# A graph layer by one-hot matrix products: one-hots interleaved by two, the row's turn at the step's end, the bias in the rows

## The chip, the cores and the metric

The kernel runs on one core of a Trainium2 chip. The metric is device time in microseconds (us) of one launch, the median of several runs. The core has five engines that run beside each other and meet only at semaphores: TensorE (matrix products; PE in the profile, its weight loads PEld), VectorE (DVE), ScalarE (ACT), GpSimd (POOL) and SyncE (SP), which here only issues transfers.

## What is computed

x has 6250 rows of 256 numbers, and there are 200,000 edges (src, dst), sorted by dst. The first layer is

```python
xt = einsum('ni,oi->no', layernorm(x), W) + b
out = segment_sum(xt[src], dst)             # a sum over the edges of each node
x = x + out / (deg + 1)[:, None]            # deg: number of edges of each node
```

The second layer (not changed) normalises the new x, takes h = x @ W_gat (256 to 16), runs attention over 131,072 other edges, and sends every node through four small expert networks. The first layer must therefore also hand over the new rows normalised and turned (columns on the partitions), and h.

## The kernel before

**Setup (up to about 150 us).** The 6250 rows form 49 tiles of 128. For tile t TensorE turns the normalised tile (`turn_row`), ScalarE copies it out of PSUM, and TensorE multiplies it by W (`through_W`, two f32 products that accumulate, line 914). ScalarE (`high`, line 715) and VectorE (`low`, line 1212) store the result as two f16 parts in X16, which stays in SBUF. TensorE may run up to four tiles ahead of `low` (four PSUM banks). Between the tiles VectorE does other work: statistics of the next seven tiles (`row_stats`), and packing and sorting of the second layer's edges. The bias b is not in the rows: each node's mean gets b times deg/(deg+1) later.

**First layer (about 169 to 1047 us).** It is a loop over *steps*, one for each tile of destination nodes (50 steps here, as their number is made even). A step holds 64 groups of edges. For each group VectorE makes two one-hot matrices from the edges' keys (`one_hots`, lines 1338 and 1340): Sl has a one at the source node's low 7 bits, OHC at its high part and window. One group after another, TensorE multiplies Sl by OHC (`build`, line 951), which gives a count matrix C, and ScalarE copies it out as f16 (`evacuate`, line 746). In the next step TensorE multiplies C by the rows X16 (`dense`, lines 959 and 960), which sums the rows of all edges of each node.

The step is written out by hand as 16 rounds, k = 0 to 15. A round has one pair of VectorE instructions that make four groups (Sl 128x512, OHC 128x392), one `build` of four matrix products with 98 columns each, one `evacuate`, and `dense` for three of the 49 tiles, two products each (four tiles in round 15). Both one-hots keep their four groups innermost: Sl is [node, 4], OHC [key, 4], in f16. The product of one group reads every fourth element, so its step through memory is 8 bytes, in the weights as in the moving operand. VectorE may be four rounds ahead of `build` (RING), and `build` two ahead of `evacuate`.

Between the rounds stands the work on the finished tile of nodes, n = q, in a step q. VectorE (`ready_node`): round 4 adds the sums (`add_sums`), 5 to 7 make 1/(deg+1) and the new row xnew (line 1361), 8 adds the bias (line 1364), 9 and 10 take statistics, 11 and 12 look at the experts' weights, 13 (`normalise`) waits for ScalarE's square root (line 752, behind `evacuate` of round 9) and writes xnb. TensorE turns xnb in round 11 (`turn_xn`), turns the fetched edge rows in round 12 (`turn_edges`), and multiplies the turned tile by W_gat in round 14 (`h_product`, line 981). ScalarE copies both results out in rounds 12 (`keep_xT`) and 15 (`keep_h`).

GpSimd runs one body for each step: it fetches the next step's edge rows with an indirect DMA (`fetch`, line 638), then stores the turned tile of one step before as two f16 parts in AG (`keep`, lines 627 and 628) and h in H (line 630). Which tile that is it reads from a small register row in SBUF, `latch`, which is shifted one place a step. `keep_xT` waits until GpSimd has kept the tile before (`kept`).

Of the kernel before, what the change touches and what calls it, by code (L numbers as in the profile page):

```python
# [95 lines left out]
def gnn_moe(nc, x, src, dst, W, b, W_gat, att_src, att_dst, b_gat, ln_g, ln_b, W1, b1, W2, b2, edges, out):  # L96
# [25 lines left out]
    FIN = 10  # L122
# [7 lines left out]
    with ExitStack() as ctx:  # L130
# [56 lines left out]
        OHC = sb("OHC", [P, RING, KW, CPS], F16, g1)  # L187
        Sl = sb("Sl", [P, RING, P, CPS], F16, g1)
        iota_four = sb("iota_four", [P, P, CPS], F16, g1)
        iota_key = sb("iota_key", [P, KW, CPS], F16, g1)  # L190
# [15 lines left out]
        latch = sb("latch", [1, 4], I32, g1)  # L206
        tiles = sb("tiles", [1, NT], I32, g1)
        tri = sb("tri", [P, P], F32, g1)
        ones_col = sb("ones_col", [P, CK], F32, g1)
        inv = sb("inv", [P, 1], F32, g1)  # L210
# [17 lines left out]
        xTs = Sl[:, :, :, :].rearrange("p a b c -> p (a b c)").bitcast(F32)[:, 0:2 * D].rearrange("p (k d) -> p k d", d=D)  # L228
# [264 lines left out]
        def _(sp):  # L493

            sp.dma_start(W_sb[:, :, :], W.rearrange("(a p) i -> p a i", p=P)).then_inc(w_in, 16)
            sp.wait_ge(pads_set, 2)
# [6 lines left out]
            for b_ in range(NT // BT):  # L503
# [12 lines left out]
                if b_ == 1:  # L516
# [3 lines left out]
                    sp.dma_start(b_bc[:, :], bcast(flat(b), D)).then_inc(small_loaded, 16)  # L520
# [73 lines left out]
        def _(pool):  # L594
# [8 lines left out]
            nc.gpsimd.iota(iota_key[:, :, :], [[1, NHB], [RADIX, WN], [0, CPS]], base=0, channel_multiplier=0, allow_small_or_imprecise_dtypes=True)  # L603
            nc.gpsimd.iota(iota_four[:, :, :], [[1, P], [0, CPS]], base=0, channel_multiplier=0, allow_small_or_imprecise_dtypes=True)
# [4 lines left out]
            nc.gpsimd.memset(ones_col[:, :], 1.0)  # L609
            nc.gpsimd.iota(iota_lo[:, :], [[1, LO]], base=0, channel_multiplier=0,  # L610
# [10 lines left out]
            def keep(n):  # L621
# [8 lines left out]
                return nc.gpsimd.tensor_copy(H[:, ds(tile, 1), :].rearrange("p a n -> p (a n)"), hst[:, :])  # L630

            def fetch(q):

                pool.wait_ge(eb_turned, q + 1)
                pool.sem_inc(pool_pace, 1)
                keeps.link(nc.gpsimd.tensor_scalar(row_idx[:, :], row_at[:, :], float(ALLROWS), None, ALU.min))
                pool.sem_inc(pool_pace, 1)
                pool.indirect_dma_start(eb[0:CK, :], None, etab, bass.IndirectOffsetOnAxis(ap=row_idx[:, 0:1], axis=0)).then_inc(erows_in, 16)
# [6 lines left out]
            with pool.Fori(0, NT) as u:  # L645
# [5 lines left out]
                with pool.Fori(0, passes) as p:  # L651
                    with keeps.body(q0 + p, 4):
                        fetch(q0 + p)
                        keeps.link(keep(q0 + p), nc.gpsimd.tensor_copy(latch[:, 2:3], tiles[:, ds(u, 1)]),
# [3 lines left out]
            with keeps.body(Q, 4):  # L658
                fetch(Q)
                keeps.link(keep(Q))  # L660
            pool.sem_inc(kept, 1)
            for n in range(1, 3):
                with keeps.body(Q + n, 4):
                    keeps.link(keep(Q + n))
# [31 lines left out]
        def _(act):  # L696
# [43 lines left out]
            act.sem_inc(xT_ready, 1)  # L740
# [39 lines left out]
            Q = half * 2  # L780
            for n in range(2):
                deviation(Q + n)
                keep_xT(Q + n)
                keep_h(Q + n)
# [85 lines left out]
        def _(pe):  # L870
            pe.wait_ge(iotas_ready, 1)

            pe.wait_ge(w_in, 16)
# [35 lines left out]
            def through_W(t):  # L909
# [3 lines left out]
                for a in range(2):  # L913
                    last = nc.tensor.matmul(PS[:, 2 + t % 4, 0:D], xTs[:, t % 2, a * P:(a + 1) * P], WT[:, a, :], start=(a == 0), stop=(a == 1))
# [24 lines left out]
            pe.wait_ge(small_loaded, 16 * 7)  # L939
# [6 lines left out]
            def build(q, k):  # L946
# [3 lines left out]
                for w in range(CPS):  # L950
                    last = nc.tensor.matmul(PS[:, k % 2, w * KW:(w + 1) * KW], Sl[:, k % RING, :, w], OHC[:, k % RING, :, w], start=True, stop=True)  # L951
# [18 lines left out]
            def turn_xn(n):  # L970
                pe.wait_ge(xn_ready, n + 1)
                pe.wait_ge(xT_ready, n + 1)
# [30 lines left out]
            for n in range(2):  # L1003
                turn_xn(Q + n)
                h_product(Q + n)
# [95 lines left out]
        def _(v):  # L1101
# [17 lines left out]
            v.wait_ge(w_in, 16)  # L1119
            vec.tensor_reduce(wsc[:, 0:1], W_sb[:, :, :], AX.XY, ALU.max, apply_absolute_value=True).then_inc(wmax_ready, 1)  # L1120
# [196 lines left out]
            v.wait_ge(small_loaded, 16 * 7)  # L1317
# [17 lines left out]
            def one_hots(q, k):  # L1335

                v.wait_ge(built, q * SCN + (k + 1))
                vec.tensor_tensor(Sl[:, k % RING, :, :], iota_four[:, :, :],  # L1338
                                  low16[:, k * CPS:(k + 1) * CPS].unsqueeze(1).to_broadcast([P, P, CPS]), ALU.is_equal)
                vec.tensor_tensor(OHC[:, k % RING, :, :], iota_key[:, :, :],  # L1340
                                  key16[:, k * CPS:(k + 1) * CPS].unsqueeze(1).to_broadcast([P, KW, CPS]), ALU.is_equal).then_inc(oh_ready, 1)
# [20 lines left out]

            def add_bias():
# [358 lines left out]
```

## Time and profile before

| | us |
|---|---|
| median of 3 runs | 2793.38 |
| lowest, highest run | 2790.39, 2793.63 |
| the profiled execution | 2787.8 |
| its span, first to last instruction | 2785.8 |
| busy: TensorE, VectorE, ScalarE, GpSimd | 2447.3, 2175.0, 1660.6, 1067.4 |

The span is 2.0 us shorter than the execution's time; what is read from the trace is a stretch of the span. In three places the engines' shares differ: setup until about 150 us, the first layer until about 1047 us, the attention until about 2210 us, and then the experts. The page's strip of 40 slices (70 us each) gives TensorE's busy share as 3, 7, 6 in the setup, 9 throughout the first layer, 8 in the attention and 9 in the experts.

### The profile page before, as it was taken

The numbers are of one execution on the slowest core, as the hardware profiler recorded it, in microseconds if no ns is written. First come the engines' busy times: TensorE is split into PE (matmuls) and PEld (weight loads), VectorE is DVE, ScalarE is ACT, GpSimd is POOL, SyncE is SP. The second block draws the span as 40 slices with busy tenths as digits, with TensorE's granted clock in tenths as the row PEclk, the third lists the DMA queues.
The fourth block names the chain that finished last, engine by engine and source line by source line (L and its number), as shares of the span: only waits on it lengthen the run. The fifth ranks groups of instructions, "written<-read, shape, count | busy, mean of one in ns | idle before, by whom it ended". The sixth has DMA issues, their size and how long they took to land. (4 is left out here: it accounts for less than half of the span.)

```text
span 2785.8 us, 77477 instructions
## 1 busy us (share of the span) xinstructions
PE 2447.3 (88%) x26176; PEld 2076.6 (75%) x26176; DVE 2175.0 (78%) x6940; ACT 1660.6 (60%) x2310; POOL 1067.4 (38%) x1388
## 2 busy tenths in 40 slices
PE   3769999999999993888888888888888759999999
PEld 2559999999999992777777777777777636666666
DVE  6868888888888875888888888888888775556556
ACT  2534444444444444777777777777777645555554
POOL 0012222222222213777777777777777400000000
PEclk9889999999999995999999999999999979999999
DMA  5300000000000004211211211111111120000000
GB/s 148 133 10 24 24 24 24 24 24 24 24 24 25 24 27 127 36 33 35 35 32 36 36 32 36 35 33 36 32 36 32 21 68 15 15 8 15 14 9 17
DMA packets 112470, 97.61 MB, mean 35 GB/s; under 512 B 41851, under 2 KB 96027, under 8 KB 112315
## 3 DMA queue, kind: packets, MB, share of 16 engines
q1 hardware_dynamic: 83675, 85.14, 10.3%
q0 software_dynamic: 28768, 12.15, 4.4%
q8 instruction: 13, 0.21, 0.0%
q14 instruction: 14, 0.11, 0.0%
HBM read 79.84 MB, written 23.76 MB: 37 GB/s over the span
## 5 line engine op out<-in xcount | busy, mean ns | idle before, releaser
L685 POOL DMA_INDIRECT rows<-att_table,istage x848 | 846.1, 998 | 282.7 <-issue 282.4
L1027 PE MATMUL PS<-M,S 128*128 128x260 f16 x6784 | 792.0, 277 | 165.0 <-DVE M L1558 165.0
L1027 PEld LDWEIGHTS PS<-M,S 128*128 128x128 f16 x6784 | 658.0, 98 | 279.9 <-issue 173.0
L746 ACT CAST C<-PS 128x392 f16<-128x392 f32 x800 | 402.7, 503 | 463.4 <-PE PS L951 463.4
L959 PE MATMUL PS<-XR,C 128*128 128x257 f16 x2499 | 603.6, 278 | 0.0
L960 PE MATMUL PS<-XR,C 128*128 128x256 f16 x2499 | 590.1, 272 | 0.0
L798 ACT ACTIVATE ST<-lob,minus_node 128x1024 f16<-128x1024 f16 x432 | 460.0, 1135 | 4.2 <-DMA lob<-lo_rows 4.2
L951 PE MATMUL PS<-OHC,Sl 128*128 128x98 f16 x3200 | 421.0, 266 | 2.2 <-DVE OHC L1340 2.2
L803 ACT ACTIVATE ST<-ST 128x4096 f16<-128x4096 f16 x108 | 390.7, 3617 | 0.1
L1338 DVE TENSOR_TENSOR Sl<-iota_four,low 128x512 f16<-128x512 f16 x800 | 337.1, 421 | 30.9 <-DVE xnb L1387 11.5
L951 PEld LDWEIGHTS PS<-OHC,Sl 128*128 128x128 f16 x3200 | 312.6, 115 | 13.4 <-issue 2.5
L1512 DVE TENSOR_SCALAR S<-iota_lo,estage 128x512 f16<-128x512 f16 x848 | 299.2, 363 | 0.0
L1340 DVE TENSOR_TENSOR OHC<-iota_key,key 128x392 f16<-128x392 f16 x800 | 284.7, 356 | 0.0
L1072 PE MATMUL PS<-AG,W1h 128*128 (+1 forms) x1248 | 267.0, 370 | 17.4 <-DVEq L1657 14.8
L959 PEld LDWEIGHTS PS<-XR,C 128*128 128x128 f16 x2499 | 259.2, 104 | 23.8
L960 PEld LDWEIGHTS PS<-XR,C 128*128 128x128 f16 x2499 | 254.6, 102 | 21.9
L858 ACT ACTIVATE hh<-PS,b1T,esc 128x512 f32<-128x512 f32 (+1 forms) x208 | 155.4, 753 | 193.0 <-PE PS L1072 184.1
L1669 DVE SCALAR_TENSOR_TENSOR hh<-hh,esc 128x512 f16<-128x512 f32 (+1 forms) x208 | 145.3, 720 | 153.4 <-ACT hh L862 153.1
L1084 PE MATMUL PS<-W2h,hh 128*128 128x256 f16 x2352 | 263.2, 272 | 1.5 <-DVE hh L1669 1.5
L1084 PEld LDWEIGHTS PS<-W2h,hh 128*128 128x128 f16 x2352 | 229.7, 98 | 36.6 <-issue 1.9
L1558 DVE TENSOR_TENSOR M<-vh,Hm 128x2080 f16<-128x2080 f16 x212 | 253.8, 1239 | 3.6
L1072 PEld LDWEIGHTS PS<-AG,W1h 128*128 128x128 f16 x1248 | 116.6, 97 | 153.9 <-issue 19.3
(309 smaller groups left out, 2410.0 us busy)
## 6 DMA issues: line engine op xcount, KB each, us to landing
lob<-lo_rows SPq DMA_DIRECT2D x108, 256.0 KB
rows<-att_table,istage POOLq DMA_INDIRECT x848
xin<-x_pad SPq DMA_DIRECT2D x50, 128.0 KB, 2.0
x_next<-xnew SPq DMA_DIRECT2D x50, 128.0 KB, 1.7
XR<-x_next SPq DMA_DIRECT2D x7, 896.0 KB, 11.2
x_pad<-in_x_dram SPq DMA_DIRECT2D x1, 6250.0 KB
out_dram<-XR SPq DMA_DIRECT2D x12, 512.0 KB
W_see<-in_L_ffn_W_dram SPq DMA_DIRECT2D x100, 56.0 KB, 1.8
```

What stands on the lines that cost most here:

```text
L685: pool.indirect_dma_start(rows[:, h, k, :], None, atable, bass.IndirectOffsetOnAxis(ap=istage[:, h * BC + k:h * BC + k + 1], axis=0)).then ...
L746: nc.scalar.copy(C[:, h, :, k * CPS * WN:(k + 1) * CPS * WN].rearrange("p a (w r) -> p w a r", r=WN), PS[:, k % 2, 0:CPS * KW].rearrange(" ...
L798: last = nc.scalar.activation(ST[:, h, j, :], lob[:, h, :], ACT.Abs, bias=minus_node[:, j:j + 1])
L803: nc.scalar.activation(flat_st, flat_st, ACT.Relu, bias=1.0, scale=-1.0).then_inc(turned_kept, 1)
L951: last = nc.tensor.matmul(PS[:, k % 2, w * KW:(w + 1) * KW], Sl[:, k % RING, :, w], OHC[:, k % RING, :, w], start=True, stop=True)
L959: nc.tensor.matmul(PS[:, PSY + h, 0:AGW], C[:, h, a, :], X16[:, a, D:2 * D + 1], start=(a == 0), stop=False, skip_group_check=True)
L960: last = nc.tensor.matmul(PS[:, PSY + h, 0:D], C[:, h, a, :], X16[:, a, 0:D], start=False, stop=(a == NHB - 1), skip_group_check=True)
L1027: last = nc.tensor.matmul(PS[:, j, 0:HIV], S[:, h, r, j * P:(j + 1) * P], M[:, h, r, part * HIV:(part + 1) * HIV], start=False, stop=False ...
L1072: last = nc.tensor.matmul(PS[:, c, 0:nt * P], W1h[:, wpart, a, e, c * P:(c + 1) * P], rhs, start=(a == 0 and wpart + xpart == 0), stop=(a ...
L1084: last = nc.tensor.matmul(o, hh[:, e % 2, hpart, c, t * P:(t + 1) * P], W2h[:, wpart, e, c, :], start=(c == 0 and hpart + wpart == 0), sto ...
L1338: vec.tensor_tensor(Sl[:, k % RING, :, :], iota_four[:, :, :], low16[:, k * CPS:(k + 1) * CPS].unsqueeze(1).to_broadcast([P, P, CPS]), ALU ...
L1512: return vec.tensor_scalar(S[:, h, r, :], iota_lo[:, :], estage[:, h, r:r + 1], None, ALU.is_equal)
```

## The change

- **One-hots interleaved by two.** Sl becomes [2, node, 2] and OHC [2, key, 2]: pairs of groups lie innermost, and two such blocks follow each other. A product now steps by 4 bytes. VectorE still makes four groups with one instruction of the same number of elements; its innermost run is 2 elements instead of 4. The two tables of constants are half as large.
- **Bias in the rows.** `through_W` gets a third product: a row of ones (1 x 128) times b (1 x 256), in f32. The sum over edges then holds deg times b, so VectorE's `add_bias` (round 8) and the factor deg/(deg+1) (line 1356, round 6) go. b is loaded second of all transfers, and its largest value goes into the scale of the rows.
- **Order in the step.** TensorE: `h_product` from round 14 to 4, of the tile turned in the step before; `turn_xn` from round 11 to 15. ScalarE: `keep_h` in round 6, the square root behind `evacuate` of round 10 instead of 9, `keep_xT` in round 15.
- **GpSimd one step later.** The turned tile has two semaphore counts at the start, so that `keep` of body n takes the tile turned in step n-2, and `keep_xT` waits for one more body. `latch` has one place more to shift, and one more body stands behind the loop.

```diff
-    FIN = 10
+    FIN = 9
-        OHC = sb("OHC", [P, RING, KW, CPS], F16, g1)
-        Sl = sb("Sl", [P, RING, P, CPS], F16, g1)
+        OHC = sb("OHC", [P, RING, CPS // 2, KW, 2], F16, g1)
+        Sl = sb("Sl", [P, RING, CPS // 2, P, 2], F16, g1)
...
             sp.dma_start(W_sb[:, :, :], W.rearrange("(a p) i -> p a i", p=P)).then_inc(w_in, 16)
+            sp.dma_start(b_bc[:, :], bcast(flat(b), D)).then_inc(w_in, 16)
...
-            def keep(n):
+            def keep(n, u=None):
...
-                keeps.link(nc.gpsimd.tensor_copy(at[:, 0:D], flat_xT), nc.gpsimd.tensor_copy(latch[:, 0:1], latch[:, 1:2]))
+                shift = [nc.gpsimd.tensor_copy(at[:, 0:D], flat_xT), nc.gpsimd.tensor_copy(latch[:, 0:1], latch[:, 1:2])]
+                if u is not None:
+                    shift.append(nc.gpsimd.tensor_copy(latch[:, 4:5], tiles[:, ds(u, 1)]))
+                keeps.link(*shift)
...
-            act.sem_inc(xT_ready, 1)
+            act.sem_inc(xT_ready, 2)
...
             def keep_xT(n):
                 act.wait_ge(xn_turned, n + 2)
-                act.wait_ge(kept, n + 1)
-                act.wait_ge(h_done, n + 1)
+                act.wait_ge(kept, n + 2)
+                act.wait_ge(h_done, n + 2)
...
                         evacuate(q, h, k)
-                        if k == 9:
+                        if k == 6:
+                            keep_h(q)
+                        if k == 10:
                             deviation(q)
-                        if k == 12:
+                        if k == 15:
                             keep_xT(q)
-                        if k == 15:
-                            keep_h(q)
...
                 for a in range(2):
-                    last = nc.tensor.matmul(PS[:, 2 + t % 4, 0:D], xTs[:, t % 2, a * P:(a + 1) * P], WT[:, a, :], start=(a == 0), stop=(a == 1))
+                    nc.tensor.matmul(PS[:, 2 + t % 4, 0:D], xTs[:, t % 2, a * P:(a + 1) * P], WT[:, a, :], start=(a == 0), stop=False)
+                last = nc.tensor.matmul(PS[:, 2 + t % 4, 0:D], ones_row[0:1, :], b_bc[0:1, :], start=False, stop=True)
...
-                    last = nc.tensor.matmul(PS[:, k % 2, w * KW:(w + 1) * KW], Sl[:, k % RING, :, w], OHC[:, k % RING, :, w], start=True, stop=True)
+                    last = nc.tensor.matmul(PS[:, k % 2, w * KW:(w + 1) * KW], Sl[:, k % RING, w // 2, :, w % 2], OHC[:, k % RING, w // 2, :, w % 2], start=True, stop=True)
...
                         build(q, k)
-                        if k == 11:
-                            turn_xn(q)
+                        if k == 4:
+                            h_product(q)
                         if k == 12:
                             turn_edges(q + 1)
-                        if k == 14:
-                            h_product(q)
+                        if k == 15:
+                            turn_xn(q)
...
-                vec.tensor_tensor(Sl[:, k % RING, :, :], iota_four[:, :, :],
-                                  low16[:, k * CPS:(k + 1) * CPS].unsqueeze(1).to_broadcast([P, P, CPS]), ALU.is_equal)
+                vec.tensor_tensor(Sl[:, k % RING, :, :, :], iota_two[:, :, :].unsqueeze(1).to_broadcast([P, CPS // 2, P, 2]),
+                                  low16[:, k * CPS:(k + 1) * CPS].rearrange("p (a b) -> p a b", b=2).unsqueeze(2).to_broadcast([P, CPS // 2, P, 2]), ALU.is_equal)
...
-                fin.link(vec.tensor_scalar(dgs[:, 2:3], dgs[:, 1:2], wsc[:, 3:4], None, ALU.mult),
-                         vec.tensor_tensor(dgs[:, 3:4], dgs[:, 1:2], acc_y[:, D:D + 1], ALU.mult))
+                fin.link(vec.tensor_scalar(dgs[:, 2:3], dgs[:, 1:2], wsc[:, 3:4], None, ALU.mult))
...
-            def add_bias():
-                fin.mark(vec.scalar_tensor_tensor(xnew[:, :], b_bc[:, :], dgs[:, 3:4], xnew[:, :], ALU.mult, ALU.add))
-
...
-                if k == 8:
-                    fin.catch()
-                    add_bias()
```

## Rows read from the trace of the kernel before

**Rows 1.** Busy time by stretch: us, then busy us (instructions) of each engine, granted clock.

```profile
38.00:143.00 105.00, 75.56 (x306) 54.57 (x307) 82.94 (x338) 59.24 (x151) 0.35 (x1) 0.85 0.34 112
170.00:1040.00 870.00, 870.00 (x8480) 814.23 (x8478) 728.60 (x2699) 428.66 (x950) 206.12 (x495) 1.00 0.08 23
```

**Rows 2.** Timeline of TensorE in one step: start us, us, engine, line, operation.

```profile
603.47 0.53 PE L951 MATMUL PS<-OHC,Sl 128*128 128x98 f16 x4
...
605.51 0.53 PE L951 MATMUL PS<-OHC,Sl 128*128 128x98 f16 x4
605.86 0.29 PE L959 MATMUL PS<-XR,C 128*128 128x257 f16 x1
...
612.68 0.52 PE L951 MATMUL PS<-OHC,Sl 128*128 128x98 f16 x4
...
618.48 0.55 PE L981 MATMUL PS<-Wg,xT 128*128 128x16 f32 x4
618.88 0.27 PE L959 MATMUL PS<-XR,C 128*128 128x257 f16 x1
...
620.78 0.53 PE L951 MATMUL PS<-OHC,Sl 128*128 128x98 f16 x4
```

**Rows 3.** Timeline of VectorE in that step, with idle time before and its releaser.

```profile
607.40 0.21 DVE L1355 TENSOR_SCALAR dgs<-dgs,wsc 128x1 f32<-128x1 f32 x1
607.53 0.15 DVE L1356 TENSOR_TENSOR dgs<-dgs,acc_y 128x1 f32<-128x1 f32 x1
...
609.15 0.35 DVE L1340 TENSOR_TENSOR OHC<-iota_key,key 128x392 f16<-128x392 f16 x1
609.42 0.48 DVE L1364 SCALAR_TENSOR_TENSOR xnew<-b_bc,dgs,xnew 128x256 f32<-128x256 f32 x1
609.82 0.42 DVE L1338 TENSOR_TENSOR Sl<-iota_four,low 128x512 f16<-128x512 f16 x1
...
613.96 0.16 DVE L1386 RECIPROCAL rstd<-std 128x1 f32<-128x1 f32 x1
...
619.64 0.35 DVE L1340 TENSOR_TENSOR OHC<-iota_key,key 128x392 f16<-128x392 f16 x1
```

**Rows 4.** Timeline of ScalarE in that step, the square root.

```profile
613.64 0.28 ACT L752 ACTIVATE std<-mv,consts 128x1 f32<-128x1 f32 x1
```

**Rows 5.** Timeline of TensorE at the loop's start.

```profile
170.91 0.55 PE L951 MATMUL PS<-OHC,Sl 128*128 128x98 f16 x4
...
171.28 0.39 PE L959 MATMUL PS<-XR,C 128*128 128x257 f16 x1
...
171.68 0.42 PE L959 MATMUL PS<-XR,C 128*128 128x257 f16 x1
```

**Rows 6.** Timeline of TensorE, later stages: short products without a step.

```profile
1500.08 1.76 PE L1017 MATMUL PS<-Tad,ST 128*128 128x52 f16 x64
...
2772.99 1.50 PE L1072 MATMUL PS<-AG,W1h 128*128 128x128 f16 x24
```

**Rows 7.** Timeline of TensorE in the setup.

```profile
119.55 1.07 PE L914 MATMUL PS<-WT,Sl 128*128 128x256 f32 x4
...
133.40 1.92 PE L914 MATMUL PS<-WT,Sl 128*128 128x256 f32 x4
```

**Rows 8.** Waits of 36 to 144 us: us in total, times, longest us.

```profile
DVE XR L1212 <- ACT XR L715: 18.1, 18, 4.5
```

**Rows 9.** Timeline of TensorE around pauses.

```profile
66.41 0.44 PE L906 MATMUL PS<-identf,xs 128*128 128x128 f32 x2 [2.49 <-ACT xs L723]
...
68.22 1.91 PE L914 MATMUL PS<-WT,Sl 128*128 128x256 f32 x4
...
1503.30 7.32 PE L1027 MATMUL PS<-M,S 128*128 128x260 f16 x64 [1.46 <-DVE M L1558]
```

**Rows 10.** Timeline of VectorE in the setup, two-operand instructions on 4-byte elements.

```profile
53.69 1.22 DVE L1225 TENSOR_TENSOR AG<-AG 128x1024 int32<-128x1024 int32 x1 [0.16 <-DVE shift L1207]
...
56.42 0.42 DVE L1233 TENSOR_TENSOR AG<-AG 128x256 f32<-128x256 f32 x1
```

More of the change, by code:

```diff
@@ L205, in gnn_moe @@
         info = sb("info", [1, IHALF + 1], I32, g1)
-        latch = sb("latch", [1, 4], I32, g1)
+        latch = sb("latch", [1, 8], I32, g1)
         tiles = sb("tiles", [1, NT], I32, g1)
@@ L209, in gnn_moe @@
         ones_col = sb("ones_col", [P, CK], F32, g1)
+        ones_row = sb("ones_row", [1, P], F32, g1)
         inv = sb("inv", [P, 1], F32, g1)
@@ L626, in keep @@
                 flat_xT = xT[:, :, :].rearrange("p a n -> p (a n)")
-                keeps.link(nc.gpsimd.tensor_copy(at[:, 0:D], flat_xT), nc.gpsimd.tensor_copy(latch[:, 0:1], latch[:, 1:2]))
+                shift = [nc.gpsimd.tensor_copy(at[:, 0:D], flat_xT), nc.gpsimd.tensor_copy(latch[:, 0:1], latch[:, 1:2])]
+                if u is not None:
+                    shift.append(nc.gpsimd.tensor_copy(latch[:, 4:5], tiles[:, ds(u, 1)]))
+                keeps.link(*shift)
                 keeps.link(nc.gpsimd.tensor_tensor(at[:, D:2 * D], flat_xT, at[:, 0:D], ALU.subtract), nc.gpsimd.tensor_copy(latch[:, 1:2], latch[:, 2:3]))
                 pool.wait_ge(hst_ready, n + 1)
-                return nc.gpsimd.tensor_copy(H[:, ds(tile, 1), :].rearrange("p a n -> p (a n)"), hst[:, :])
+                return (nc.gpsimd.tensor_copy(H[:, ds(tile, 1), :].rearrange("p a n -> p (a n)"), hst[:, :]),
+                        nc.gpsimd.tensor_copy(latch[:, 2:3], latch[:, 3:4]))
             def fetch(q):
@@ L635, in fetch @@
                 pool.sem_inc(pool_pace, 1)
-                keeps.link(nc.gpsimd.tensor_scalar(row_idx[:, :], row_at[:, :], float(ALLROWS), None, ALU.min))
+                keeps.link(nc.gpsimd.tensor_scalar(row_idx[:, :], row_at[:, :], float(ALLROWS), None, ALU.min),
+                           nc.gpsimd.tensor_copy(latch[:, 3:4], latch[:, 4:5]))
                 pool.sem_inc(pool_pace, 1)
@@ L653, in _ @@
                         fetch(q0 + p)
-                        keeps.link(keep(q0 + p), nc.gpsimd.tensor_copy(latch[:, 2:3], tiles[:, ds(u, 1)]),
+                        keeps.link(*keep(q0 + p, u),
                                    nc.gpsimd.tensor_scalar(row_at[:, :], row_at[:, :], float(P // GRAIN), None, ALU.add))
@@ L659, in _ @@
                 fetch(Q)
-                keeps.link(keep(Q))
+                keeps.link(*keep(Q))
             pool.sem_inc(kept, 1)
-            for n in range(1, 3):
+            for n in range(1, 4):
                 with keeps.body(Q + n, 4):
-                    keeps.link(keep(Q + n))
+                    keeps.link(*keep(Q + n))
                     keeps.skip(1)
@@ L773, in _ @@
                         evacuate(q, h, k)
-                        if k == 9:
+                        if k == 6:
+                            keep_h(q)
+                        if k == 10:
                             deviation(q)
-                        if k == 12:
+                        if k == 15:
                             keep_xT(q)
-                        if k == 15:
-                            keep_h(q)
             Q = half * 2
             for n in range(2):
+                keep_h(Q + n)
                 deviation(Q + n)
                 keep_xT(Q + n)
-                keep_h(Q + n)
+            keep_h(Q + 2)
             act.wait_ge(nlev_ready, 1)
@@ L871, in _ @@
             pe.wait_ge(iotas_ready, 1)
-            pe.wait_ge(w_in, 16)
+            pe.wait_ge(w_in, 32)
             for kin in range(2):
@@ L1003, in _ @@
             for n in range(2):
+                h_product(Q + n)
                 turn_xn(Q + n)
-                h_product(Q + n)
+            h_product(Q + 2)
             pe.wait_ge(nlev_ready, 1)
@@ L1118, in _ @@
             vec.memset(hst[:, :], 0.0)
-            v.wait_ge(w_in, 16)
-            vec.tensor_reduce(wsc[:, 0:1], W_sb[:, :, :], AX.XY, ALU.max, apply_absolute_value=True).then_inc(wmax_ready, 1)
+            v.wait_ge(w_in, 32)
+            link(vec.tensor_reduce(wsc[:, 0:1], W_sb[:, :, :], AX.XY, ALU.max, apply_absolute_value=True),
+                 vec.tensor_reduce(wsc[:, 1:2], b_bc[:, :], AX.X, ALU.max, apply_absolute_value=True))
+            vec.scalar_tensor_tensor(wsc[:, 0:1], wsc[:, 1:2], 1.0 / D, wsc[:, 0:1], ALU.mult, ALU.max).then_inc(wmax_ready, 1)
             nats = slice(0, EROWS)
@@ L1316, in _ @@
             v.sem_inc(loh_ready, 1)
[L1317 removed]
+            v.wait_ge(small_loaded, 16 * 6)
             v.sem_inc(oh_ready, 1)
```

22 lines of the change are left out of this document (11 added, 11 removed).

## The prediction, made before the changed kernel was run

> **What bounds the kernel now.** I read the strip and the table of stretches first, then one step of the first layer in the timelines, engine by engine, then the waits of the setup. The change touches only the setup and the first layer.
>
> In the first layer TensorE is busy all of 870 us, at full clock (2.4 GHz) [rows 1]. From one step's first `build` to the next takes 620.78 - 603.47 = 17.31 us, and nine rounds take 612.68 - 603.47 = 9.21, so 1.023 a round [rows 2]. VectorE is busy for 84% (728.6 of 870) only by count [rows 1]: between its instructions stand waits for its own results and 1.3 us at the loop's turn, and in 47 steps that I laid over each other every start-to-start time is the same within 0.02 us at nearly all places. Just one place gives way: the reciprocal of round 13 starts at 613.96, 0.04 us behind the end of ScalarE's square root at 613.64 + 0.28 [rows 3, 4]; it stands 0.28 to 0.33 behind its one-hot where 0.27 is the unhindered time. So VectorE by itself would need about 17.28 us a step, and **both engines are at their limit**. Whoever shortens one gets nothing without the other.
>
> **TensorE's part.** Four builds take 605.86 - 605.51 = 0.35 us, 87 ns each [rows 2]. Products without a step cost far less: 64 of 52 columns take 1.76 us, 25 ns each from start to start ((1.76 - 0.18) / 63), and 24 of 128 columns take 1.50, 56 ns each ((1.50 - 0.22) / 23) [rows 6]; between them, 98 columns would be 44 ns. What makes up the other 43 ns? At the loop's start, where the granted clock is the lower level (1.2 GHz: a pair of dense products takes 171.68 - 171.28 = 0.40 us there, against (1.023 - 0.35) / 3 = 0.22 at 2.4 GHz), four builds take 0.37 us, 92 ns each [rows 5]. The dense ones nearly double with the halved clock, the builds don't. So they are not limited by the array but by how fast the 8-byte step is read: 98 x 8 = 784 bytes passed over in 87 ns, 9 bytes a ns. With a step of 4 bytes that is 392 bytes, 43.5 ns by this rate, which meets the 44. The other bound is that nothing changes (87): if each element costs its own read, whatever the step. No row has a 2-byte operand with a 4-byte step. I take 44: it is what the reading rate and the array's own time both give. Then 64 builds save 64 x 43 ns = 2.75 us a step, and TensorE's own work is 14.56 us. The two turns and `h_product` (0.40 us, 618.88 - 618.48 [rows 2]) are moved, not changed.
>
> On this the Trainium skill has a rule that speaks against the change: in "Advanced Engine Details and Errata", section "Memory Cachelines", SBUF has lines of 16 bytes and two hits on a line are enough for full speed. An 8-byte step has two hits. By that rule the builds already run at full speed, the layout would gain nothing, and the time is that of the first rival below. The rows contradict it so far as 87 ns are not 44 at 2.4 GHz; that lines are the unit of reading would still fit the rate.
>
> **VectorE's part.** Without line 1364 the one-hot of the next round follows the last one after 0.27 (609.42 - 609.15) instead of 609.82 - 609.15 = 0.67: 0.40 saved. Without line 1356 (607.53 - 607.40) 0.13 are saved; the wait for line 1355's result stays [rows 3]. The one-hots have the same number of elements; I take their time as unchanged (last rival). Together 17.31 - 0.53 = **16.78 us a step**.
>
> **The round through three engines.** The square root now stands behind `evacuate` 10, `h_product` before it. From the first build of a step to that of round 10: 10 rounds of 1.023 - 4 x 0.043 = 0.85, and 0.40, together 8.9. From a build's start to the reciprocal behind the square root: 613.96 - 612.68 = 1.28, less 0.13 for shorter builds [rows 2, 3]. From there to the end of the next step's first one-hots: 619.64 + 0.35 - 613.96 = 6.03, and about 0.15 until TensorE starts. Sum 16.2 us: under 16.78, so VectorE alone sets the pace, with 0.5 us to spare. Each ns of a build adds 43 ns to this round (40 + 3), so VectorE stays the bound until 44 + 13 = 57 ns.
>
> What the moves queue up: `turn_xn` waits in TensorE's queue ahead of round 15's four dense tiles, but xnb is made two rounds of one-hots before. `keep_xT` now waits for one more GpSimd body. That body ends some 1.3 us after `keep_h` of round 6, nine rounds ahead. `fetch` is issued when the edge rows of the step before have been turned, a whole step ahead of its use. GpSimd's one more copy of a latch, about 0.2 us, lies in its pauses. All that at nothing; if GpSimd's larger instructions meet VectorE's at other places than now, I allow 0.1 us a step to either side.
>
> The loop: 49 intervals x 0.53 = **-26 us**.
>
> **The setup.** 49 tiles get one product more, recorded as two of 256 columns: at full clock 0.23 us each ((1.07 - 0.38) / 3), at half clock 0.43 ((1.92 - 0.63) / 3) [rows 7], so 0.45 or 0.86 a tile. Rows with one partition instead of 128 I count as the same. TensorE has 29 us free of 105, the mean clock is 0.85 [rows 1], and VectorE's sorting hides much: it takes 1.4 to 1.7 us a tile against TensorE's 1.22 at full clock, 1.67 with the addition. Where VectorE waits for the row (18 times, 18.1 us in total [rows 8]) nothing hides it: the first two tiles (1.7 us), the batch at 54 to 62 us (2.6), the eight last tiles at 133 to 144 (two at half clock, six at full: 4.4). The four batches between have two slow tiles each and little spare time; I count 1.3 each. Sum **+14 us**. Bounds: 4 (the last batch alone) to 42 (49 x 0.86). The load of b lies behind that of W, ahead of a wait, and VectorE's look at it in front of 8.4 us of waiting for edges: nothing.
>
> **The end of the loop.** Two nodes' chains lose the two instructions: -1 us. One more `keep` stands before the last row's turn, which has 4 us to wait anyway: 0.
>
> Sum: -26 + 14 - 1 = -13 us. The profiled execution (2787.8) would become 2775; against the median 2793.4, which is 5.6 above it, **2780 us**.
>
> **Rivals.**
>
> 1. *The step of 4 bytes reads as slowly as that of 8* (0.19). Then the changed order makes it slower: the round through three engines is 10 x 1.023 + 0.40 + 1.28 + 6.03 + 0.15 = 18.1 us, more than TensorE's own 17.31. 49 x 0.8 = +39, with the setup +13: 2845. For it: f32 products, whose elements lie 4 bytes apart, take 0.23 us for 256 columns, 0.9 ns a column, the rate of the builds [rows 7]. Against it: these do double at half clock, so the array limits them. The point from which it decides: above 57 ns a build the round is longer than VectorE's 16.78; at 63 ns it is 16.2 + 19 x 0.043 = 17.0, so the loop gains 0.3 x 49 = 14 us, just what the setup costs; beyond that the kernel is slower than before.
>
> 2. *TensorE's clock falls* (0.23). In the new step TensorE stands still for 16.78 - 14.56 = 2.2 us, in one piece at the step's turn. After a pause of 2.49 us at 66 us the clock fell: four f32 products took 1.91 us instead of 1.07. After pauses of 1.46 us in the attention it did not: 64 products in 7.32 us, 113 ns each [rows 7, 9]. 2.2 lies between. If three rounds then run at the lower clock (about as long as the slow stretch at 68 us), the dense products cost 3 x 3 x (0.40 - 0.22) = 1.6 us more and the round is 16.2 + 1.6 = 17.8, 1.0 over VectorE's step; the next pause is the shorter for it and that step is spared. In a third of the steps: +17, 2797; in half of them +25, 2805.
>
> 3. *In between* (0.11): builds at 57 to 75 ns, or a setup that costs over 20 us: 2785 to 2810.
>
> 4. *The one-hots lose their speed* (0.02). 512 two-byte elements take 0.42 us, as long as 256 four-byte ones; 1024 of these take 1.22 [rows 3, 10], 1.05 ns an element, double. At that rate 904 elements a round cost 0.47 us more, 7.5 a step: +370. The skill ("Vector Engine (DVE) Microarchitecture Reference", section 5.1) asks for more than one innermost element, and two are left.
>
> **How the numbers follow.** Forecast 0.45, its own range 2768 to 2793. From 2764 to 2825 the range holds nearly all of the forecast, of rival 2 and of 3; outside are rivals 1 and 4. 0.2% is 5.6 us, about what a measurement of this kernel can tell from none. Faster: nine tenths of the forecast, and a third of rivals 2 and 3: 0.51. Same: 0.15. Slower: 0.34.
>
> **What would show it.** Builds at 44 ns start to start, and pauses of TensorE that end at the one-hots (line 1340's successor) at the step's turn. An unbroken VectorE with 16.78 us a step. A granted clock of 1.00 in the loop. The loop's first `build` some 14 us later. It fails if a build takes over 57 ns, if the clock in the loop is under 0.97, if the one-hots get longer, or if the setup grows by over 25 us.

## The result and the profile after

The changed kernel takes **2841.1 us** (median of 4 runs, 2838.9 to 2842.3) against 2791.9 for the kernel before on the same chip (4 runs, 2786.3 to 2793.6): ratio 1.018, interval 1.017 to 1.019. It is slower by 49 us. The prediction was 2780 with a range of 2764 to 2825, so the time is outside it, on the other side of no change.

The busy time by stretch in the changed kernel, columns as in [rows 1], with the first stretch again the setup and the second the first layer; then two stretches of 4 us inside one step of the layer:

```profile
38.00:143.00 105.00, 104.89 (x252) 60.81 (x253) 54.20 (x232) 39.04 (x96) 0.00 (x0) 1.00 0.26 86
170.00:1040.00 870.00, 755.51 (x8045) 652.62 (x8043) 696.82 (x2498) 415.94 (x927) 240.35 (x585) 0.98 0.08 22
...
560.00:564.00 4.00, 1.81 (x15) 1.29 (x14) 3.27 (x13) 0.95 (x3) 1.68 (x5) 0.84 0.03 8
564.00:568.00 4.00, 4.00 (x38) 3.27 (x37) 3.77 (x17) 1.49 (x3) 0.00 (x0) 0.73 0.00 0
```

In the setup TensorE was busy for 75.56 of 105 us [rows 1]; now it is busy all the time, and VectorE has become the idle one (54.20 instead of 82.94). In the layer it is the reverse: TensorE has pauses, and the granted clock, 1.00 throughout before, falls in some stretches.

**The setup.** TensorE's timeline over one tile (line 922 is the old pair of products, line 923 the added one, line 914 the turn of the row, which was line 906):

```profile
42.41 0.69 PE L914 MATMUL PS<-identf,xs 128*128 128x128 f32 x2
42.89 1.91 PE L922 MATMUL PS<-WT,Sl 128*128 128x256 f32 x4
44.74 1.22 PE L923 MATMUL PS<-b_bc,ones_row 1*128 1x256 f32 x2
45.89 0.69 PE L914 MATMUL PS<-identf,xs 128*128 128x128 f32 x2
```

The waits of 36 to 240 us, columns as in [rows 8]:

```profile
ACT XR L722 <- PE PS L923: 101.8, 48, 2.7
DVE XR L1224 <- ACT XR L722: 87.2, 41, 5.7
```

TensorE's costliest groups of 38 to 236 us: line, operation, out<-in, count | busy us, mean ns of one | idle before:

```profile
L922 PE MATMUL PS<-WT,Sl 128*128 128x256 f32 x196 | 94.1, 636 | 0.0
L923 PE MATMUL PS<-b_bc,ones_row 1*128 1x256 f32 x98 | 59.7, 710 | 0.0
L914 PE MATMUL PS<-identf,xs 128*128 128x128 f32 x98 | 33.6, 448 | 3.1 <-ACT xs L730 3.1
```

A tile takes 45.89 - 42.41 = 3.48 us, and TensorE hardly pauses (3.1 us in all ahead of its products). The four old products take 1.91 us, here and in nearly all tiles (1.91 to 2.08): that is the figure of 1.2 GHz; at 2.4 GHz they took 1.07 [rows 7]. So TensorE stays at its lower level through the whole setup although it does nothing but products. (The column of the granted clock reads 1.00 there, and the durations contradict it. Where the two differ, read the clock from a product whose time is known at both levels.) 98 one-row products take 59.7 us, and what is more, the other products lose the higher clock. VectorE's wait for the rows [rows 8] grows from 18.1 to 87.2 us, and the first `build` comes at 237.2 instead of 169.3 us: **+68 us**, five times the 14 of the prediction.

**The loop.** TensorE's timeline at a turn after which the clock is low, at the turn of the step behind it, and at a normal one (lines 960 and 968 were 951 and 959):

```profile
562.95 0.51 PE L960 MATMUL PS<-OHC,Sl 128*128 128x98 f16 x4 [2.19 <-DVE OHC L1352]
563.26 0.41 PE L968 MATMUL PS<-XR,C 128*128 128x257 f16 x1
...
564.54 0.54 PE L960 MATMUL PS<-OHC,Sl 128*128 128x98 f16 x4
...
580.35 0.36 PE L960 MATMUL PS<-OHC,Sl 128*128 128x98 f16 x4 [1.21 <-DVE OHC L1352]
...
614.37 0.36 PE L960 MATMUL PS<-OHC,Sl 128*128 128x98 f16 x4 [2.15 <-DVE OHC L1352]
614.57 0.27 PE L968 MATMUL PS<-XR,C 128*128 128x257 f16 x1
```

VectorE at the last of these turns:

```profile
612.87 0.22 DVE L1345 SCALAR_TENSOR_TENSOR key<-keyf,iota_win 128x64 f16<-128x64 f32 x1
613.13 0.84 DVE L1350 TENSOR_TENSOR Sl<-iota_two,low 128x512 f16<-128x512 f16 x1
613.89 0.35 DVE L1352 TENSOR_TENSOR OHC<-iota_key,key 128x392 f16<-128x392 f16 x1
614.16 0.41 DVE L1350 TENSOR_TENSOR Sl<-iota_two,low 128x512 f16<-128x512 f16 x1
```

GpSimd at that turn (line 765 is ScalarE's copy of the turned row, `keep_xT`):

```profile
612.09 0.39 POOL L629 CAST AG<-xT 128x256 f32 x1 [0.78 <-ACT xT L765]
...
613.05 0.64 POOL L633 TENSOR_TENSOR AG<-xT,AG 128x256 f32 x1 [0.28 <-POOL latch L631]
```

The first dense product now starts 0.20 us behind its first build (614.57 - 614.37), where it was 0.35 [rows 2]: builds of 45 to 50 ns. At the lower clock four of them take 563.26 - 562.95 = 0.31 us, so that they now slow down with the clock, which the builds before did not (0.37 against 0.35 [rows 2, 5]). TensorE waits for VectorE's one-hots at each turn, 2.13 to 2.21 us at three turns of four and 1.21 at the fourth. After one of the three long pauses the clock is low, and a round takes 564.54 - 562.95 = 1.59 us instead of 0.85; the short pause is the one behind that step. VectorE's steps, measured from one `xnb` to the next (line 1395), come in fours: 17.71, 16.99, 16.75, 16.81 us. The mean over 49 intervals is 17.05 against 17.31 before. That is **-13 us** for the loop, half of the -26.

The balance: setup +68; from the first build to the first product of the attention 920.6 instead of 934.8 us, -14; the rest 1682.4 instead of 1681.7, +1. Together +54, which is the difference of the two profiled spans (2840.2 and 2785.8).

The last two fences show a third thing. The first one-hot of a step takes 0.84 us, the next one 0.41, and GpSimd's `TENSOR_TENSOR` (the lower half of a kept row, two operands) lies on it from 613.05 to 613.69. In the kernel before it met only `keyf` (rows in the section on runs 6 to 8). Its place comes from the new order: GpSimd's keeping begins when ScalarE has copied out the turned row (`<-ACT xT L765`), and the row is turned in round 15 now, at the step's end. I had priced such meetings at nothing, plus or minus 0.1 us a step.

### The profile page after: what moved, and what is told of

Same layout as the page of the kernel before. It is cut to its first block and busy times, and to the rows that moved or that the text cites. A ratio compares the mean times of both kernels' runs of the same rounds, so it can differ in the third digit from the quotient of the medians.

```text
span 2840.2 us, 77706 instructions
## 1 busy us (share of the span) xinstructions
PE 2434.8 (86%) x26278; PEld 1977.4 (70%) x26278; DVE 2163.1 (76%) x6838; ACT 1662.0 (59%) x2311; POOL 1110.8 (39%) x1499
## 5 line engine op out<-in xcount | busy, mean ns | idle before, releaser
L969 PE MATMUL PS<-XR,C 128*128 128x256 f16 x2499 | 604.1, 276 | 0.0
L1350 DVE TENSOR_TENSOR Sl<-iota_two,low 128x512 f16<-128x512 f16 x800 | 355.6, 444 | 30.6 <-DVE xnb L1395 11.2
L960 PE MATMUL PS<-OHC,Sl 128*128 128x98 f16 x3200 | 284.3, 211 | 95.3 <-DVE OHC L1352 95.2
L960 PEld LDWEIGHTS PS<-OHC,Sl 128*128 128x128 f16 x3200 | 228.8, 99 | 136.6 <-issue 109.0
L968 PEld LDWEIGHTS PS<-XR,C 128*128 128x128 f16 x2499 | 249.9, 100 | 26.1
L969 PEld LDWEIGHTS PS<-XR,C 128*128 128x128 f16 x2499 | 245.9, 98 | 24.4
```

The costliest lines, as they stand in the source:

```text
L968: nc.tensor.matmul(PS[:, PSY + h, 0:AGW], C[:, h, a, :], X16[:, a, D:2 * D + 1], start=(a == 0), stop=False, skip_group_check=True)
L969: last = nc.tensor.matmul(PS[:, PSY + h, 0:D], C[:, h, a, :], X16[:, a, 0:D], start=False, stop=(a == NHB - 1), skip_group_check=True)
L1350: vec.tensor_tensor(Sl[:, k % RING, :, :, :], iota_two[:, :, :].unsqueeze(1).to_broadcast([P, CPS // 2, P, 2]), low16[:, k * CPS:(k + 1) * ...
```

## The experiments

Each kernel was timed beside the kernel before on the same chip; three chips were used, and the kernel before had medians of 2790.1 (runs 1 to 4), 2789.1 (5 to 8) and 2787.1 (9 to 11). The ratios are to these. Runs 1, 7 and 8 leave b out of the result. "Step" is the mean of 49 intervals of `xnb`, "clock" the granted clock of 260 to 1000 us.

| run | kernel | time us | ratio (interval) | first build | step | clock |
|---|---|---|---|---|---|---|
| | before | 2791.9 | 1 | 169.3 | 17.31 | 1.00 |
| | changed | 2841.1 | 1.018 (1.017, 1.019) | 237.2 | 17.05 | 0.97 |
| 1 | changed, no third product | 2775.2 | 0.994 (0.993, 0.996) | 172.4 | 17.05 | 0.97 |
| 2 | changed, product over 128 rows | 2778.6 | 0.996 (0.994, 0.997) | 177.5 | 17.05 | 0.97 |
| 3 | the same in 16-bit | 2776.2 | 0.995 (0.993, 0.996) | 170.5 | 17.05 | 0.98 |
| 4 | before, bias as one-row product | 2854.0 | 1.023 (1.021, 1.025) | 236.7 | 17.31 | 1.00 |
| 5 | 3, and ten products in the pause | 2765.3 | 0.991 (0.989, 0.993) | 175.5 | 16.83 | 1.00 |
| 6 | before, interleave by two | 2775.5 | 0.995 (0.993, 0.997) | 174.0 | 17.05 | 0.95 |
| 7 | before, no bias on VectorE | 2789.2 | 1.000 (0.999, 1.001) | 168.1 | 17.30 | 1.00 |
| 8 | 6 and 7 together | 2740.5 | 0.982 (0.981, 0.984) | 174.3 | 16.36 | 1.00 |
| 9 | 8 with the product of run 3 | 2742.4 | 0.984 (0.982, 0.986) | 169.4 | 16.39 | 1.00 |
| 10 | 5, GpSimd's sum is a copy | 2753.4 | 0.988 (0.986, 0.990) | 170.4 | 16.55 | 1.00 |
| 11 | 9, GpSimd's sum 0.9 us later | 2762.2 | 0.991 (0.989, 0.992) | 174.5 | 16.74 | 1.00 |

### Runs 1 to 4: is it the product's length, or its one row?

Theory A: products with one row leave TensorE at the lower clock. Theory B: it is the length of the added work. Run 1 drops the product (b is left out of the result).

```diff
-  last = nc.tensor.matmul(PS[:, 2 + t % 4, 0:D], ones_row[0:1, :], b_bc[0:1, :], start=False, stop=True)
```

> The changed kernel without the third product in the setup: b is left out of the rows and of the result, everything else stays (VectorE's short step, interleave by two, new order). Both theories of the setup (A: one-row products keep TensorE at the lower clock; B: the product's own length does it) expect the setup as long as before, first build at about 170 us instead of 237. The loop then shows its own gain, 49 steps of about 17.05 instead of 17.31: -13 us. Sum: 2791.9 - 13 = about 2779 us. If the setup is still long, the cause is not the product.

Run 2 computes the same sum over 128 rows, each 1/128 of b.

```diff
-  ones_row = sb("ones_row", [1, P], F32, g1)   ...   nc.gpsimd.memset(ones_row[:, :], 1.0)
+  ones_row = sb("ones_row", [P, P], F32, g1)   ...   nc.gpsimd.memset(ones_row[:, :], 1.0 / P)
-  ... ones_row[0:1, :], b_bc[0:1, :] ...
+  ... ones_row[:, :], b_bc[:, :] ...
```

> The changed kernel with the product over 128 rows instead of one (a 128x128 matrix of 1/128 times b on all partitions): the same columns, the same type, the same sum. A (the clock stays low because one-row products hardly count as work): the clock rises as in the kernel before, four products of a tile in 1.07 us, setup 10 to 25 us longer than before, time 2789 to 2804 us. B (the length of the added product does it): TensorE stays at half speed, 49 tiles x (3.47 - 0.3) = 155 us of rows instead of 170, time about 2826 us.

Run 3 does it in one 16-bit product: 64 rows hold b rounded to 16 bits, 64 the rest of b.

```diff
+  link(vec.tensor_copy(b_two[:, :], b_bc[:, :]))
+  link(vec.tensor_tensor(b_two[P // 2:P, :], b_bc[P // 2:P, :], b_two[P // 2:P, :], ALU.subtract))
+  ... matmul(PS[:, 2 + t % 4, 0:D], ones_row[:, :], b_two[:, :], ...)      # ones_row: 2 / P, f16
```

> The changed kernel with the bias as one f16 product over 128 rows (64 rows of b in f16, 64 rows of what f16 leaves, times 1/64). A product of 256 f16 columns takes 0.11 us at full and 0.21 at half clock, so 5 to 10 us over 49 tiles, partly hidden. A and B: time 2779 + 3 to 8 = about 2784 us, faster than before by about 8 us.

Run 4 puts only the one-row product into the kernel before, and takes VectorE's two instructions out.

```diff
+  nc.tensor.matmul(PS[:, 2 + t % 4, 0:D], ones_row[0:1, :], b_bc[0:1, :], start=False, stop=True)
```

> The kernel before with one part of the change: b in the rows by the one-row product, and VectorE's two bias instructions gone. Interleave by four, old order in the step. Setup longer by 67 us as in the changed kernel (A and B). The loop: VectorE needs 16.75 us, but TensorE still 17.31, so no gain if both engines are at their limit; if VectorE alone set the pace, -26 us. Time 2791.9 + 67 = 2859 us (2833 in the other case).

TensorE's timeline of run 2 at the place of the rows above (lines as there):

```profile
40.98 1.06 PE L923 MATMUL PS<-b_bc,ones_row 128*128 128x256 f32 x2
41.83 0.63 PE L914 MATMUL PS<-identf,xs 128*128 128x128 f32 x2
42.26 1.44 PE L922 MATMUL PS<-WT,Sl 128*128 128x256 f32 x4
43.53 0.59 PE L923 MATMUL PS<-b_bc,ones_row 128*128 128x256 f32 x2
43.96 0.38 PE L914 MATMUL PS<-identf,xs 128*128 128x128 f32 x2
44.18 1.03 PE L922 MATMUL PS<-WT,Sl 128*128 128x256 f32 x4
45.05 0.59 PE L923 MATMUL PS<-b_bc,ones_row 128*128 128x256 f32 x2
```

The clock rises at 43 us, and a tile takes 45.05 - 43.53 = 1.52 us instead of 3.48, with the same number of products of the same number of columns. Without the product (run 1) the first build is at 172.4 us, so the long setup is the product's. In run 2 it is at 177.5 us, 5 later, and the time is 3.4 us longer: less than the 10 to 25 us that theory A said. Run 3 is at 170.5 and takes 2776.2 us, 8 less than expected; the first build varies by 5 us between kernels with the same setup (runs 3, 5 and 10), so no cost of the 16-bit product can be told from that. Run 4 shows the one-row product's price beside the old order and layout: 236.7, and +64 us in the time, with an unchanged step of 17.31. Theory B falls as the main cause: the one row costs 60 us here (237.2 - 177.5).

A part of the 60 is length all the same. At the lower clock the pair takes 41.83 - 40.98 = 0.85 us over 128 rows (run 2) and 45.89 - 44.74 = 1.15 over one row (changed kernel), 0.30 x 49 = 15 us in all. The other 45 go with the clock. What it is in a one-row product that leaves the clock low, no run tells, and no number of rows between 1 and 128 was tried.

### Runs 6 to 8: which engine bounded the step?

The prediction said both did: TensorE 17.31, VectorE 17.28. Run 6 has the interleave by two alone, run 7 no bias on VectorE alone (b left out of the result), run 8 both (b left out too); all three keep the old order.

```diff
-  OHC = sb("OHC", [P, RING, KW, CPS], F16, g1)              # runs 6 and 8
+  OHC = sb("OHC", [P, RING, CPS // 2, KW, 2], F16, g1)      # Sl, the iotas and the builds likewise
-  fin.mark(vec.scalar_tensor_tensor(xnew[:, :], b_bc[:, :], dgs[:, 3:4], xnew[:, :], ALU.mult, ALU.add))   # 7 and 8
```

> The kernel before with the one-hots interleaved by two and nothing else. The builds of a round should fall from 0.35 to 0.19 us (16 rounds: TensorE has 2.6 us less in a step). Theory A, VectorE bounds nearly as much as TensorE did: its instructions of a step still add to 17.28, so the step stays 17.28 to 17.31 and the time is 2790 (2786 to 2794). Theory B, VectorE's 17.28 holds idle time that TensorE's waits caused: the step falls to 16.8, the time to 2765. If the longer waits lower the clock in some steps as in the changed kernel, up to 0.24 a step come on top: 2802.

> The kernel before without VectorE's two instructions of the bias in a step (0.49 us by their durations); b is left out of the result, TensorE and the interleave by four as before. Theory A, TensorE bounds the step: 17.31 stays, the time is 2790 (2786 to 2794). Theory B, VectorE alone bounds it: 16.82 a step, 49 x 0.49 = 24 less, 2766.

> The kernel before with the one-hots interleaved by two and without VectorE's two instructions of the bias (b is left out of the result), but the row's turn, its wait and GpSimd's keeping of turned rows where they were. It stands against the changed kernel without the third product (2775, steps of 17.05 on average) and tells what the new order is worth. Theory A, the order matters: the row's turn at TensorE's eleventh round waits for VectorE's last rounds, TensorE has no pause of over 1 us in one piece, the clock stays at 1.00 and steps are 16.8: 2790 - 49 x 0.5 = 2765, 10 better than the changed kernel without its product. Theory B, the order is needed: VectorE waits for the turn or for the kept rows, a step is 17.0 to 17.3, 2775 to 2790.

Run 7 behaves as theory A says (17.30): TensorE bounded the step. Run 6 lies between its theories, at 2775.5 us. With short builds VectorE's step is 16.85 and 17.27 in turn, so VectorE with the bias needs 16.85 at most, not 17.28, and TensorE alone was the bound by 17.31 - 16.85 = 0.46 us. Run 8 agrees: 16.36 and the 0.49 of the bias make 16.85. The slack was in two places that I had counted as VectorE's own: the idle time ahead of the loop's memset, and `keyf`. Here is VectorE in the kernel before, GpSimd there, and then VectorE, GpSimd and TensorE in run 6 (its line 974 is `turn_xn`):

```profile
617.43 0.06 DVE L1422 MEMSET fresh<- 128x1 f32 x1 [1.32 <-issue]
618.50 0.38 DVE L1331 TENSOR_SCALAR keyf<-kint,base_of 128x64 f32<-128x64 int32 x1 [0.24 <-DVE lowi L1329]
```

```profile
618.19 0.64 POOL L628 TENSOR_TENSOR AG<-xT,AG 128x256 f32 x1 [0.19 <-POOL latch L627]
```

```profile
614.99 0.06 DVE L1422 MEMSET fresh<- 128x1 f32 x1 [1.06 <-issue]
616.07 0.26 DVE L1331 TENSOR_SCALAR keyf<-kint,base_of 128x64 f32<-128x64 int32 x1 [0.24 <-DVE lowi L1329]
616.72 0.75 DVE L1338 TENSOR_TENSOR Sl<-iota_two,low 128x512 f16<-128x512 f16 x1
```

```profile
616.55 0.64 POOL L628 TENSOR_TENSOR AG<-xT,AG 128x256 f32 x1 [0.19 <-POOL latch L627]
```

```profile
595.67 0.44 PE L974 MATMUL PS<-identf,xnb 128*128 128x128 f32 x2 [0.98 <-DVEq L1388]
...
596.61 0.36 PE L951 MATMUL PS<-OHC,Sl 128*128 128x98 f16 x4
...
612.51 0.69 PE L974 MATMUL PS<-identf,xnb 128*128 128x128 f32 x2 [1.80 <-DVEq L1388]
...
614.28 0.53 PE L951 MATMUL PS<-OHC,Sl 128*128 128x98 f16 x4
```

The two places give 0.26 + 0.12 = 0.38 us a step; the other 0.08 I did not find. `keyf` was long because GpSimd's sum lay on it. What the 0.26 at "issue" waited for no run tells; that it went when TensorE got shorter is all that is shown (and that this idle time is 1.41 us in run 7, where VectorE alone has less to do). In every other step of run 6 the sum lies on the first one-hot instead (0.75): these are its long steps. The clock puts it there. Behind the pause of 1.80 us TensorE runs at the lower level, and from `turn_xn` to the next build takes 614.28 - 612.51 = 1.77 us instead of 596.61 - 595.67 = 0.94 in the step before; so the turned row reaches GpSimd late.

Run 8 is the surprise: 16.36 us a step, 0.7 less than the changed kernel without its product (run 1), and 35 us faster. Only the order differs: TensorE turns the row in round 11 and GpSimd keeps it without delay. Theory A had its sign, but expected 16.8 and no pause of over 1 us; there is one of 1.66 us ahead of `turn_xn`, and the clock stays at 1.00. So the new order costs 0.7 us a step.

### Runs 5, 10, 9 and 11: what the new order costs

Two mechanisms are in sight: the clock after the 2.15 us pause, and GpSimd's two-operand instruction on VectorE's one-hot. Run 5 fills half of the pause of run 3 with work that nobody reads.

```diff
+  if k == SCN - 1:
+      for _ in range(10):
+          nc.tensor.matmul(PS[:, 4, 0:D], X16[:, 0, 0:P], X16[:, 0, 0:D], start=True, stop=True)
```

> The kernel of run 3 (third product over 128 rows in 16-bit) with ten products of 256 columns more per step, behind the last round's four x 128 x 96 ones, into a PSUM bank that nobody reads in the loop (their sums are thrown away). They fall into TensorE's pause at the step's turn, which was 2.15 us long, and leave about 1.1 of it. Theory A, the clock: the pause is what lowers the granted clock in one step of about four, and that alone makes those steps 17.71 instead of 16.8 us. Then every step is 16.75 to 16.85, the granted clock reads 1.00 in all of the loop, the 49 steps lose 49 x (17.05 - 16.80) = 12 us, and the time is 2776 - 12 = 2764. Theory B: the long step comes from somewhere else (a DMA, GpSimd, the keeping of a turned row) and the lower clock only goes with it: the pattern 17.71, 16.99, 16.75, 16.81 stays, 2776, or longer by what the added products hold up (up to 50 x 0.5 = 25).

The pause at the turn is about 1.05 us (0.99 to 1.07), the clock 1.00, the steps 16.81 and 16.88, the time 11 us less where theory A said 12. The lower clock cost 17.05 - 16.83 = 0.22 us a step (49 x 0.22 = 11).

Run 10 is run 5 with GpSimd's sum as a copy of one operand. The lower part of a kept row is then the row once more, so the result is wrong, and not only less exact as the expectation says; the work of the layer's loop is the same but for this instruction.

```diff
-  nc.gpsimd.tensor_tensor(at[:, D:2 * D], flat_xT, at[:, 0:D], ALU.subtract)
+  nc.gpsimd.tensor_copy(at[:, D:2 * D], flat_xT)
```

> The kernel of run 5 (new order, ten products in the pause, clock 1.00) with one edit: GpSimd's difference of a kept row (two operands, 128 x 256 f32, 0.64 us) is a copy of one operand; the kept rows lose their lower 16-bit half, so the result is less exact. Theory A: the two-operand instruction is what stretches VectorE's first Sl from 0.43 to 0.84; then that Sl is 0.43, a step 16.83 - 0.41 = 16.42, the time 2765.3 - 49 x 0.41 = 2745. Theory B: any GpSimd instruction of that size at that place does it: Sl stays at 0.8, 2765; in between if the copy's 0.39 us cost half (2755).

It lies between the theories: 16.55 us a step, 0.28 less than run 5. GpSimd and VectorE in that run:

```profile
602.33 0.40 POOL L634 CAST AG<-xT 128x256 f32 x1 [0.26 <-POOL latch L632]
```

```profile
602.43 0.57 DVE L1357 TENSOR_TENSOR Sl<-iota_two,low 128x512 f16<-128x512 f16 x1
```

A copy stretches the one-hot too, so two operands aren't needed. What the one-hot grows by follows how long GpSimd's instruction still runs when VectorE's begins: 602.73 - 602.43 = 0.30 us, and the one-hot is 0.14 longer. In the changed kernel it was 613.69 - 613.13 = 0.56 left and 0.41 longer. Run 9 goes back to the old order with everything computed.

```diff
-  if k == 15:
+  if k == 11:          # and h_product, deviation, keep_xT, keep_h and GpSimd's keep as in the kernel before
       turn_xn(q)
```

> The kernel of run 3 (interleave by two, third product over 128 rows in 16-bit, no bias on VectorE) with the order of the kernel before: the row's turn behind TensorE's eleventh round, GpSimd's keeping not delayed. It computes everything. Theory A: the new order costs the loop 0.42 us a step (GpSimd's difference of a kept row lies on VectorE's first Sl one-hots, 0.84 instead of 0.43 us) and 0.24 a step on the clock; in the old order a step is 16.37 as in run 8, the setup is that of run 3 (first build 3 us later than in the kernel before), and the time is 2740.5 + 1 to 5 = 2742 to 2746. Theory B: run 8 was quick only because b was left out of the rows (other data, other routing): then 2765 to 2776.

It measures 2742.4, the lower end of what theory A said. TensorE, GpSimd and VectorE of run 9 about a step's turn (line 979 is `turn_xn`, line 631 GpSimd's sum):

```profile
608.01 0.44 PE L979 MATMUL PS<-identf,xnb 128*128 128x128 f32 x2 [1.68 <-DVEq L1397]
```

```profile
610.99 0.67 POOL L631 TENSOR_TENSOR AG<-xT,AG 128x256 f32 x1 [0.19 <-POOL latch L630]
```

```profile
611.59 0.25 DVE L1341 TENSOR_SCALAR keyf<-kint,base_of 128x64 f32<-128x64 int32 x1 [0.24 <-DVE lowi L1339]
611.98 0.23 DVE L1343 SCALAR_TENSOR_TENSOR key<-keyf,iota_win 128x64 f16<-128x64 f32 x1
612.24 0.42 DVE L1348 TENSOR_TENSOR Sl<-iota_two,low 128x512 f16<-128x512 f16 x1
```

The sum ends at 611.66, ahead of `key` and the one-hot, which are unhindered. TensorE's pause has moved to round 11, where it waits for xnb, and is 1.68 us; the granted clock stays at 1.00. Theory B falls: with b in the rows run 9 is within 2 us of run 8. Run 11 delays GpSimd's sum in run 9 by seven small copies and changes nothing else.

```diff
+  *[nc.gpsimd.tensor_copy(pause_to[:, z, :], pause_from[:, :]) for z in range(7)]
```

> The kernel of run 9 (old order) with seven copies of 128 x 1 on GpSimd ahead of its difference of a kept row, which puts it about 0.9 us later against VectorE: from beside kint and lowi (it began 0.03 us behind kint) to beside keyf, key and the first Sl. Nothing else is moved. Theory A (the place of this one instruction decides): Sl goes from 0.43 to 0.6 to 0.85, a step from 16.37 to 16.5 to 16.8, the time is run 9's + 8 to 20. Theory B (the turn at the step's end is what costs, not GpSimd): the step stays 16.37, run 9's time within 3 us.

GpSimd and VectorE of run 11:

```profile
609.26 0.64 POOL L635 TENSOR_TENSOR AG<-xT,AG 128x256 f32 x1 [0.19 <-POOL pause_to L634]
```

```profile
609.41 0.57 DVE L1347 SCALAR_TENSOR_TENSOR key<-keyf,iota_win 128x64 f16<-128x64 f32 x1
610.01 0.42 DVE L1352 TENSOR_TENSOR Sl<-iota_two,low 128x512 f16<-128x512 f16 x1
```

The step grows from 16.39 to 16.74 (49 x 0.35 = 17 us), the time by 20 us, as theory A's upper end says. But the victim is `key`, the two-input instruction ahead of the one-hot (0.57 instead of 0.23), not the one-hot itself: the sum starts 0.15 us ahead of `key`, so for the one-hot the delay was too short.

The decomposition of the step closes: run 9 has 16.39; GpSimd's sum on the one-hot adds 0.41 (0.84 - 0.43), which makes 16.80, and run 5 has 16.83; the clock adds 0.22, which makes 17.05, the changed kernel's step. What is left of the 0.44 between runs 9 and 5 (0.03) is not explained.

## Why the prediction was wrong, point by point

- **The setup term failed, and with it the sign.** The sentence was "Rows with one partition instead of 128 I count as the same". As a duration that is off by a third: the pair takes 1.15 us at the lower clock (45.89 - 44.74), where I had 0.86 for 128 rows, which run 2 confirms (0.85). That makes 15 us. The larger part, some 45, is what I left out: the clock that such products leave to the others. Even my upper bound of 42 took the old products at their old clocks, and only the added ones at the lower one. The measured cost was 68 against the +14 of the sum. Over 128 rows, as I had priced it, run 2 against run 1 shows 5 by the first build, which varies by 5, and 3.4 by the time; so the 14 looks too high for the case that it described.
- **Builds at 44 ns: right.** 45 to 50 were measured, and rival 1 falls. For this case, so does the rule of the Trainium skill ("Advanced Engine Details and Errata", section "Memory Cachelines") that two hits on a line of 16 bytes are enough: the step of 8 bytes has two and took 87 ns, that of 4 bytes has four and takes little more than half.
- **VectorE's 16.78: the number was met, the reason was not.** Steps at full clock are 16.75 and 16.81 in the changed kernel, 16.83 on average in run 5. But VectorE's own floor is at most 16.85 with the bias (run 6) and 16.36 without (run 8), and GpSimd's sum added 0.41. Two errors of 0.4 us cancelled, which is luck. The first was the step "VectorE by itself would need about 17.28 us": equal start-to-start times in all steps only show that the loop repeats, not that nothing in it waits for TensorE. The idle 1.32 us ahead of the memset was the place to doubt. With the clock at its upper level in all steps the loop would have gained 49 x (17.31 - 16.83) = 24 us of the forecast 26.
- **"Whoever shortens one gets nothing without the other": half wrong.** Shortening VectorE alone gave nothing (run 7), shortening TensorE alone gave 14 us (run 6).
- **GpSimd at nothing, or 0.1 us: wrong by a factor of four.** I had named the meeting and not looked where it would fall. The keeping follows the row's turn, and with that it moved from just behind the memset to the first one-hots.
- **Rival 2 came true beside the forecast.** I gave it 0.23 and +17 us for a third of the steps; it was one in four and 49 x 0.22 = 11. The mechanism, the pause of 2.2 us in one piece and the shorter pause in the next step, went as written.
- **The rest** (order of queues, load of b, end of the loop, one-hots at full speed) shows no cost: the stages behind the loop differ by 0.7 us.

The sum with measured terms: setup +68; loop 49 x (-0.92 from the layout and the bias, run 9 against before; +0.44 from the order, run 5 against run 9; +0.22 from the clock, run 3 against run 5) = 49 x -0.26 = -13; around the loop -1; behind it +1. That is +55 against the +54 of the two profiled spans; the medians differ by 49.

## What to carry to other kernels

A small product that sits among large ones should have as many rows as they have: spread its operand over the partitions, as runs 2 and 3 do, instead of using one. Before moving a GpSimd instruction, write down which two-input VectorE instructions run where it lands, and price each meeting at what is left of GpSimd's instruction. And an engine's floor is known only from a run in which the other engine has room. Here the same layout with the old order (run 9) is 1.6% faster than the kernel before (ratio 0.984) and 3.4% faster than the changed one (0.984 against 1.018).

## What the runs showed of the hardware that was not expected

- TensorE busy for 104.89 of 105 us with products of one and of 128 rows in turn stays at 1.2 GHz for all of the setup; with 128 rows in each it first reaches 2.4 GHz in the second tile, at 43 us (run 2). At 1.2 GHz the one-row pair of 256 columns also takes longer, 1.15 us instead of 0.85.
- The clock is low after one in three of the changed kernel's pauses of 2.13 to 2.21 us, and after each of run 6's of 1.80 us, which come in every second step. It is low in no step of run 9 (pauses of 1.68 us), run 11 (up to 1.72) and run 5 (about 1.05). Length alone doesn't order the first two; what the engine does around the pause differs too, and no run here takes these apart.
- A VectorE instruction with two inputs that starts while GpSimd's runs grows by what is left of it less about 0.15 us, in all four cases shown: 0.56 left and +0.41 (changed), 0.47 and +0.32 (run 6), 0.49 and +0.34 (run 11), 0.30 and +0.14 (run 10, where GpSimd has one operand). In nearly all such meetings of these runs between 260 and 1000 us the difference is 0.13 to 0.16. The Trainium skill ("SBUF — State Buffer", section "Who interferes with whom") says that such a VectorE instruction and a GpSimd instruction that reads SBUF exclude each other, and that the later one waits in full. The traces agree but for the 0.15 us.
